# Four graph layers on one core: the second half of the neighbour search placed in the second layer of the graph before, ranks and list in its third, averages in one bank

**Profile.** The page is one execution under the profiler, slowest core; times in us unless marked ns, Lnnn a source line. Parts: engine busy times, 40 slices in busy tenths (PEclk is TensorE's granted clock), DMA queues, the critical chain, the costliest instruction groups (busy, mean ns, idle before and its releaser), DMA issues.

```text
span 1971.4 us, 33207 instructions
## 1 busy us (share of the span) xinstructions
PE 1359.1 (69%) x11811; PEld 1019.1 (52%) x11843; DVE 1436.9 (73%) x4182; ACT 1131.2 (57%) x1545; POOL 1072.6 (54%) x959
## 2 busy tenths in 40 slices
PE   0002687786868687787768687787768788786875
PEld 0001466566546466466556465466555566555643
DVE  6734557997689857897589857897679855884476
ACT  1100445964578635864578636774568735973685
POOL 2777777447748367447748467456757477100000
PEclk9999898887888888888888889888888889897988
DMA  5543243104521244113521243113531142000000
GB/s 162 144 72 72 48 61 105 21 19 105 84 63 35 84 57 107 23 22 102 83 67 31 85 58 106 25 23 97 84 70 28 28 62 53 11 12 1 1 1 11
DMA packets 73915, 114.51 MB, mean 58 GB/s; under 512 B 16723, under 2 KB 50646, under 8 KB 73686
## 3 DMA queue, kind: packets, MB, share of 16 engines
q0 software_dynamic: 29696, 60.88, 18.8%
q1 hardware_dynamic: 43990, 50.95, 7.8%
HBM read 103.37 MB, written 8.39 MB: 57 GB/s over the span
## 4 chain that ended last, share of the span: by engine, by line
PE 36%; DVE 29%; ACT 19%; issue 10%; POOL 4%; DVEq 0%; DMA 0%; SPq 0%; ACTq 0%; POOLq 0%; another core or an unknown queue 0%
PE ps_a L876 7%; ACT pos L600 7%; DVE pos L1279 7%; PE ps_a L946 5%; PE ps_e L808 5%; POOL gathered L424 4%; ACT vp_sb L586 3%; PE ps_e L898 3%; ACT h L527 3%; PE ps_n L924 3%; PE ps_a L913 2%; DVE best_in L1062 2%; DVE gathered L1166 2%; PE ps_m L959 2%; PE ps_m L924 2%
## 5 line engine op out<-in xcount | busy, mean ns | idle before, releaser
L424 POOL DMA_INDIRECT gathered<-feature_table,idx x832 | 944.3, 1135 | 434.7 <-issue 248.2
L600 ACT ACTIVATE pos<-ps_e,big_dst 128x1024 bf16<-128x1024 f32 x552 | 566.4, 1181 | 39.7 <-PE ps_e L808 27.0
L946 PE MATMUL ps_a<-vp_sb,pos 128*128 128x102 bf16 x4096 | 275.0, 234 | 157.3 <-DVE v_sb L1357 81.7
L946 PEld LDWEIGHTS ps_a<-vp_sb,pos 128*128 128x128 bf16 x4096 | 248.2, 112 | 200.5 <-issue 137.8
L1279 DVE TENSOR_TENSOR pos<-pos,mask_t 128x1024 bf16<-128x1024 bf16 x512 | 323.4, 683 | 18.2 <-ACT pos L600 17.4
L418 POOL TENSOR_TENSOR all_out<-all_out,recip 128x1024 f32<-128x1024 f32 x8 | 15.5, 1934 | 428.9 <-DVE recip L1376 428.9
L876 PE MATMUL ps_a<-vp_sb,pos 128*128 128x129 bf16 x3072 | 207.7, 232 | 50.4 <-DVE pos L1300 45.8
L876 PEld LDWEIGHTS ps_a<-vp_sb,pos 128*128 128x128 bf16 x3072 | 191.1, 103 | 65.2 <-DVE pos L1300 61.2
L1166 DVE TENSOR_TENSOR gathered<-gathered 128x128 f32<-128x128 f32 (+2 forms) x256 | 128.2, 521 | 60.8 <-DMA gathered<-feature_table,idx 56.4
L1326 DVE CUSTOM_DVE_ANT_0 pos<-ps_e,pos 128x1024 f32<-128x1024 f32 x64 | 77.6, 1213 | 128.9 <-ACT pos L659 127.2
L808 PE MATMUL ps_e<-h_t,src_bc 128*128 128x512 f32 x288 | 143.2, 620 | 0.0
(11 more groups left out here) (174 smaller groups left out, 2327.6 us busy)
## 6 DMA issues: line engine op xcount, KB each, us to landing
adj_sb<-in_adj SPq DMA_DIRECT2D x32, 1024.0 KB, 5.3
gathered<-feature_table,idx POOLq DMA_INDIRECT x832
xin<-in_x SPq DMA_DIRECT2D x8, 512.0 KB, 5.4
x<-in_x SPq DMA_DIRECT2D x8, 512.0 KB, 4.6
feature_table<-h SPq DMA_DIRECT2D x8, 512.0 KB, 3.8
out_x<-xres SPq DMA_DIRECT2D x8, 512.0 KB
over_rows<-feature_table,over_idx POOLq DMA_INDIRECT x96
w_sb<-in_w SPq DMA_DIRECT2D x1, 128.0 KB
```

Of the source, the lines that this page charges most:

```text
L424: pool.indirect_dma_start(out=out, out_offset=None, in_=tables[parity], in_offset=bass.IndirectOffsetOnAxis(ap=index, axis=0)).then_inc(do ...
L600: act.activation(pos[:, head % 2, j, :], wide_e[head % 2 if g else 1], ACT.Relu, bias=big_dst[:, j, head:head + 1], scale=STEEP).then_inc( ...
L946: last = pe.matmul(tiles_a[:, t, 0:6 * W], pos[:, head % 2, j, rows(t)], vp[1][:, j, head, :, :].rearrange("p k w -> p (k w)"), start=(j = ...
```

**Old kernel.**

| what | value |
|---|---|
| median of three runs | 1971.71 us (1970.92 to 1971.86) |
| the profiled execution | 1973.16 us, span 1971.4 us |
| TensorE busy | 1359.1 us, 69% |
| VectorE (DVE) busy | 1436.9 us, 73% |
| ScalarE (ACT) busy | 1131.2 us, 57% |
| GpSimd (POOL) busy | 1072.6 us, 54% |
| mask pass of one row tile (L1044), mean | 684 ns |
| choosing pass (L1142) | 1226 ns |

**Reference program.**

```python
# first layer: of each node the 25 first neighbours, their features' maximum
pri = -jnp.arange(N, dtype=jnp.float32)
vals, idx = jax.lax.top_k(jnp.where(A != 0, pri, -inf), 25)
agg = where(valid, X[idx], -inf).max(axis=2)
agg = where(degree <= 25, maximum(agg, 0.0), agg)
out = relu(concat([X, agg]) @ W + b)
# second layer: attention of one head, e = lrelu(src_i + dst_j) on the graph's edges
out = softmax(where(adj > 0, e, -9e15)) @ Wh
# third layer: attention by q.k, masked by the graph
e = lrelu((q @ k.T) / sqrt(128)); out = relu(softmax(where(graph == 0, -1e9, e)) @ h)
# fourth layer: as the second with 8 heads of 16 features
```

**Patch.** The second half of the search of graph b+1 stands in graph b: its four row tiles between the averages of the second layer, its selection behind them. The first half of graph b+2 stays in the third layer. Ranks, choice, list and the turned choice of graph b+1 stand in the third layer's loop, in the bank `ps_n`, and the third layer's averages all use `ps_m`, so each waits until the one before is read. The reductions of gathered rows are spread anew, and the gather of the longer rows' rest comes behind tile 5 and not behind tile 3. The ring has three buffers on both sides.

```diff
-        chosen = score[:, :].rearrange("p (t o) -> p t o", t=T)
+        chosen = o1[:, :, :].rearrange("p a w -> p (a w)").bitcast(F16)[:, 0:N].rearrange("p (t o) -> p t o", t=T)
-        rank_ps = ps_e[:, 0, 0:T + 1]
-        listed_ps = ps_e[:, 0, 32:32 + OVER]
-        chosen_ps = ps_e[:, 1, :].bitcast(F16)
+        rank_ps = ps_n[:, 0:T + 1]
+        listed_ps = ps_n[:, 32:32 + OVER]
+        chosen_ps = ps_n[:, :].bitcast(F16)
...
 # SyncE
+                    store_table(b + 2, parity)
                     load_adj_half(b + 2, 1)
-                    store_table(b + 2, parity)
 # GpSimd, gathers
-                    if t == HALF - 1:
+                    if t == T - 3:
                         rest(nb, parity, 0)
 # ScalarE: turn_chosen(b + 1) from the second layer's t == 3 to the third layer's t == 6
...
 # TensorE, attention
-                    pe.wait_ge(mask_t_ready, b * T + T)
-                    rank(b + 1)
-                    if has_next and t == 1:
-                        list_chosen(b + 1)
...
+                    if has_next and t == 1:
+                        rank(b + 1)
+                    if has_next and t == 3:
+                        list_chosen(b + 1)
...
-                        if u >= 2:
-                            pe.wait_ge(x3_ready, b * T + u - 1)
-                        elif u == 0 and has_next:
+                        if u:
+                            pe.wait_ge(x3_ready, b * T + u)
+                        elif has_next:
                             pe.wait_ge(h0_t_ready, (b + 1) * 2 + 2)
                         for j in range(T):
-                            last = pe.matmul((ps_m, ps_n)[u % 2][:, 0:C], p_t[u % 2][:, rows(j)], hp[:, j, :],
+                            last = pe.matmul(ps_m[:, 0:C], p_t[u % 2][:, rows(j)], hp[:, j, :],
                                              start=(j == 0), stop=(j == T - 1))
+                    if has_next and t == 5:
+                        turn_chosen(b + 1)
...
 # VectorE, attention
+                def run_second(n=1):
+                    for _ in range(n if has_next else 0):
+                        search(b + 1, 1 - parity, nxt, 1, next(second))
...
-                if has_next:
-                    choose(b + 1, 1 - parity, nxt)
                 run_sum()
                 for t in range(T):
                     combine1(b, t)
+                    if t in (0, 2, 4, 6):
+                        run_second()
                     if t in (1, 5):
                         run_sum()
-                    if t == 2 and has_next:
-                        list_over(b + 1, 1 - parity)
...
                 layer_shift(b, 1, 1)
+                run_second(3)
...
                     if t < T:
                         masked_max(b, t)
+                    if t == 1 and has_next:
+                        choose(b + 1, 1 - parity, nxt)
                     if t >= 2:
                         combine2(b, t - 2)
-                    if t == 2 and has_next:
-                        reduce_over(b + 1, nxt)
...
-                    if t == 5:
+                    if t == 4 and has_next:
+                        list_over(b + 1, 1 - parity)
+                    if t in (4, 7):
                         run_sum()
-                    if t in (1, 3, 4, 6, 7):
-                        run_search()
+                    if t in (2, 3, 5, 6, 7):
+                        run_first()
...
-                run_search(2)
-                run_sum()
+                run_first(2)
+                if has_next:
+                    reduce_over(b + 1, nxt)
...
-                    if head in (1, 2, 3, 4, 5, 6, 7):
-                        run_search()
...
 # VectorE, before the first graph: only the first half of graph 1 is searched
                 reduce(0, nxt0, t)
-                if t == HALF:
+                if t == T - 3:
                     reduce_over(0, nxt0)
-                if t == HALF + 1:
                     begin(0)
-                for _ in range(2):
-                    if t < T - 2:
-                        search(1, 1, nxt0, *next(parts0))
-            search(1, 1, nxt0, *next(parts0))
+                if t < T - 2:
+                    search(1, 1, nxt0, *next(parts0))
```

More of the change, by code:

```diff
@@ L632, in attention @@
                         .then_inc(o1_ready, 1)
-                    if has_next and t == 3:
-                        turn_chosen(b + 1)
                     if t == 5:
@@ L668, in attention @@
                         act.activation(p_t[(t - 1) % 2], wide_a, ACT.Copy).then_inc(probs_t_ready, 1)
+                    if has_next and t == 6:
+                        turn_chosen(b + 1)
                     if has_far and t == 4:
@@ L761, in list_chosen, with turn_chosen @@
                 last.then_inc(listed_done, 1)
+            def turn_chosen(nb):
+                pe.wait_ge(over_idx_ready, nb + 1)
                 for t in range(T):
@@ L884, in attention @@
                 pe.wait_ge(h_t_ready, b * 6 + 4)
-                if has_next:
-                    pe.wait_ge(over_idx_ready, b + 2)
-                    pe.wait_ge(chosen_t_ready, b + 2)
                 wide(wide_e[0], qk_w[:, 0, :], h_t).then_inc(qk_done, 1)
@@ L931, in attention @@
                 spread_source(b, 1, 0)
+                if has_next:
+                    pe.wait_ge(chosen_t_ready, b + 2)
                 turn_max(b, 1)
@@ L991, in _ @@
             pe.wait_ge(setup_v, 12)
+            pe.wait_ge(h0_t_ready, 2)
             rank(0)
             list_chosen(0)
+            turn_chosen(0)
+            pe.wait_ge(chosen_t_ready, 1)
             for f in range(2):
@@ L1147, in list_over @@
                 dve.wait_ge(listed_done, nb + 1)
-                dve.wait_ge(chosen_turned, nb + 1)
                 dve.tensor_scalar(over_idx[:, parity, :], listed_ps, -1.0, float(N), ALU.mult, ALU.add)\
@@ L1337, in combine2 @@
                 dve.wait_ge(v_att, ch.value)
-                dve.scalar_tensor_tensor(out=o2[:, t % 2, :], in0=(ps_m, ps_n)[t % 2][:, 0:C], scalar=recip[:, t, 0:1],
+                dve.scalar_tensor_tensor(out=o2[:, t % 2, :], in0=ps_m[:, 0:C], scalar=recip[:, t, 0:1],
                                          in1=wb_bc[:, :], op0=ALU.mult, op1=ALU.add).then_inc(v_att, ch.one())
@@ L1393, in attention, with run_first, run_sum @@
                 nxt = Own()
-                parts = iter(SEARCH_PARTS)
+                first, second = iter(range(HALF + 3)), iter(range(HALF + 3))
                 sums = iter(range(T))
-                def run_search(n=1):
+                def run_first(n=1):
                     for _ in range(n if has_far else 0):
-                        search(b + 2, parity, nxt, *next(parts))
-                def run_sum(n=1):
+                        search(b + 2, parity, nxt, 0, next(first))
+                def run_second(n=1):
                     for _ in range(n if has_next else 0):
+                        search(b + 1, 1 - parity, nxt, 1, next(second))
+                def run_sum():
+                    if has_next:
                         reduce(b + 1, nxt, next(sums))
```

**Effect.** About level: a run takes 0.38% more time than it did.

The changed kernel takes 1979.72 us (1979.19 to 1981.63), the kernel before 1972.03 us beside it: a ratio of 1.0038, 95% interval 1.0027 to 1.0048. It is slower by 7.7 us, and 11.7 us over the forecast.

What follows compares the result with a forecast made beforehand. Each stretch was given its own limit, VectorE in the heads and in the burdened averages. Six graphs of -9.8+5+1+2, about -11 us, and +8 us for the seventh made -3 us: 1968 us, range 1940 to 1994.

Steps and rivals of the forecast that it cites:

- heads relieved: Heads, bound by VectorE: taking the search's second half out gives about 9.8 us in each of six graphs, 59 us together.
- averages burdened: Second layer's averages of seven graphs: four row tiles enter, 12 to 14 us of VectorE; stretch ends about 5 us later.
- the one bank for the third layer's averages: Third layer's averages: the single bank costs little, as the sum it waits for stands a row earlier; no size given.
- The gap behind the averages, 1 us left over: Behind the second layer's averages: selection parts, about 10 us, fill a mostly free gap; 1 us left over.
- Third layer, 2 us a graph: Third layer: choosing, one more reduction, and TensorE's ranks and list add some 2 us.
- The seventh graph, +8 us: Seventh graph: its heads had no search to lose, so the additions elsewhere make it 8 us longer.
- just in time: Gathers of the last four tiles begin later but were expected in time for their reductions.
- the fear that late gathers hold it in every graph: Last reductions: late gathers hold VectorE 3 us a graph more, then 1990 us; the strongest way to the other side.

**Why the prediction was wrong.**

The forecast was 1968 us, a small gain out of two large terms, heads relieved and averages burdened. Measured were 1979.72 us, a ratio of 1.0038. The time lay inside the range, but the sign was wrong.

**The main cause: the one bank for the third layer's averages.** These eight products of a graph used two PSUM banks in turn (`ps_m`, `ps_n`), and the change puts them all in `ps_m`. The prediction said that this costs little, because the sum that each average waits for stands a row tile's work earlier. That holds for the first seven of a graph: the trace shows no wait for the read before them. Behind the last row there is no work left to stand between: the eighth average waits until VectorE has read the seventh. The trace shows at least 1.06 us of idle TensorE there in each of eight graphs, and the sums of the last two averages 3.08 us apart in place of 1.79. That step of the prediction failed. With the last average alone put back into the other bank the changed kernel took 1954.99 us, 0.992 of the kernel before. With the other bank but the same wait kept it took 1978.73 us, so the wait is the cause. The kernel before with nothing changed but the single bank took 1997.53 us, 1.0121 (1.0104 to 1.0138). The bank thus costs 24 to 25 us, more than the whole loss, and the rest of the change gains about 17.

**Its size.** The wait itself accounts for some 10 us, 1.29 us (3.08 less 1.79) in eight graphs. The rest of the 24 us stands behind it: with the single bank alone 9.9 us came in the third layer, about the wait itself, 4.8 us between it and the heads, and 9.8 us in the heads, where nothing had been changed. In the heads the rows show where: a stretch at the lower TensorE clock (1.2 in place of 2.4 GHz) has come to lie on products that VectorE then waits for, directly or for what TensorE does behind them. With the single bank alone they are the third head's in the first six graphs: in the fourth graph 57 matmuls took 4.11 us at a granted clock of 0.64, before 2.74 us at 1.00, and the third and fourth head sums stood 12.41 us apart in place of 11.11. These six graphs make 7.3 of the 9.8 us, and the last head of the last two the other 2.5. In the changed kernel it is the last head of the second to sixth graph (4.34 us at 0.61; with the last average's bank given back 2.74 us at 1.00). The mean clock does not tell this: a stretch at the lower clock beside the path costs nothing (in the kernel before one of about 7 us lies between the fourth and the fifth head sum of the fourth graph, which stand 9.21 us apart; with the single bank none lies there, and they stand 9.22 us apart), and with the single bank alone the heads of the second to sixth graph are longer at a higher mean (0.93, before 0.90). That both parts come with the wait is shown; why it moves these stretches as it does is not settled, as no run held the clock fixed.

On this the Trainium skill's page PSUM — Partial Sum Buffer, section "Summary: rules for kernel authors", has the rule to target a different bank (or at least a different quadrant) where PSUM is read while a matmul runs. In this case's runs one bank with a wait for the read did as well for seven averages of eight; for the eighth the wait cost 24 us of 1972.

**What hid part of it.** With the last average's bank given back the same change gained 16.8 us, where the forecast's terms without the bank add up to a gain of 3 us. Together they were put some 14 us too high, mostly the averages (28.5 us measured then, 35 forecast), the gap behind them (3.3 for 7) and the additions to the third layer (8.5 for 14). This made up for more than half of the bank's 24 us; that the time came within 12 us of the forecast is luck to that extent.

**Heads relieved, 9.8 us a graph.** The mechanism was right: VectorE set their pace, and without the search ScalarE and TensorE do. (The prediction speaks of the third layer there; the rows are those of the fourth layer's heads.) The changed kernel gained 8.2 us in the third graph (68.2 to 60.0 us). With the last average's wait away the heads took 58.45 us, the 58.4 us that the seventh graph had shown before without a search; over all graphs the heads gave back 57.6 us then (59 forecast) and 47.4 us with the wait.

**Averages burdened, 5 us in each of seven graphs.** Right in kind: 28.9 us over the run, 4.1 us a graph. With the four row tiles moved behind the averages these took 20.2 us again and the gap behind them 10 us more, at 2030.88 us in all in a single run, so the row tiles on VectorE are what lengthens them.

**The gap behind the averages, 1 us left over.** Less was left over than the 7 us forecast: the gap changed by -0.7 us over the run, and by +3.3 us with the last average's bank given back. In the fourth graph the selection, put at 10 us, took 7.6 us there, and VectorE had waited 9.34 us for ScalarE in that gap before.

**Third layer, 2 us a graph for choice, one more reduction, ranks and list.** Over the run it grew by 29.2 us, of which 20.7 us go with the last average's wait (4.6 us of them come back before the heads): half is the wait itself, and in the fourth graph, for one, the eight transposes and the seventh average ahead of it took 1.7 us more at the lower clock. 8.5 us are left, below the 14 us forecast. The extra reduction of gathered rows, put into the last row and counted in those 2 us, is not on the path: moved into the heads it changed nothing that the intervals show (1978.01 us, 1.0027, 1.0017 to 1.0036).

**The seventh graph, +8 us.** It measured +7.2 us, but this is not the sum that was forecast (averages 5, gap 1, third layer 2), and in part luck: averages +4.5, gap -0.1, third layer +2.0, of which the last average's wait is 1.3, from there to the heads -1.3, heads +2.1. The last is a wait of 2.09 us for its last gather, which the forecast had as just in time. From the first graph's averages on VectorE waits for gathered rows in this graph alone (also 5.08 us for the longer rows' rest, ahead of the heads, where the stretch got shorter all the same), so the fear that late gathers hold it in every graph did not come true.

**What to carry to other kernels.**

A double buffer that is hidden all through a loop can still be needed at its last step, where there is no further iteration between the write and the read: look at the loop's end by itself before taking one of two banks away. Where an earlier copy of a stretch already runs without the work in question (here the seventh graph's heads, 58.4 us), its time can forecast what taking that work out gives (58.45 us here once the wait was gone). When several parts of a change are bundled and the sum is near nothing, run the parts alone: here one was worth +24 us and the rest -17.

**What the runs showed of the hardware that was not expected.**

A wait of about a microsecond of TensorE cost more than twice itself, repeatably: +23.9 us put into the kernel before, -24.7 us taken out of the changed one, for a direct 10.3 us.

In these traces TensorE's granted clock does not follow from the gap next to it alone. At the end of the third layer's loop of the fourth graph TensorE waits 1.99 us for ScalarE in the changed kernel and with the last average in the other bank alike. In the first it falls from 2.4 to 1.2 GHz there, so that eight transposes take 1.91 us and the average behind them 2.82 us (granted clock 0.62 over the two). In the second it does not, and they take 1.09 and 1.95 us (1.00). The second kernel:

```profile
989.10 1.09 PE L912 MATMUL ps_a<-ident,pos 128*128 128x128 f32 x8 [1.99 <-ACT pos L650]
990.03 1.95 PE L926 MATMUL ps_m<-pos 128*128 128x128 f32 x16
991.82 1.95 PE L926 MATMUL ps_n<-pos 128*128 128x128 f32 x16
```
